# Other ring sizes and other weights in the order of an attention stage

**Profile.** One profiled execution on the slowest core, in us unless ns is written; L12 is line 12 of the kernel. 1 busy time (PEld: TensorE's weight loads), 2 busy tenths in 40 slices (PEclk: granted clock), 3 DMA queues, 4 the chain that ended last, 5 costly groups with the idle time before them and its releaser, 6 DMA issues. The chain is left out here.

```text
span 1946.9 us, 37065 instructions
## 1 busy us (share of the span) xinstructions
PE 1836.1 (94%) x13224; PEld 967.9 (50%) x13224; DVE 1658.6 (85%) x2905; ACT 1384.2 (71%) x2739; POOL 243.4 (13%) x219
## 2 busy tenths in 40 slices
PE   7847999999999999999999999999999997979998
PEld 4525443443544444354544445445444424658886
DVE  5977999999998999999899999999999901648886
ACT  3422666668786888888788888877888895765653
POOL 4730000000000000000000000000000002754442
PEclk9975999999998999999999999999999998999999
DMA  5863000000103000000300000010000004212330
GB/s 172 240 176 86 19 19 19 19 19 1 29 2 91 10 10 10 10 11 2 83 18 10 10 10 7 7 51 18 2 2 2 2 2 147 76 52 98 108 108 33
DMA packets 58668, 87.05 MB, mean 45 GB/s; under 512 B 9412, under 2 KB 31428, under 8 KB 58504
## 3 DMA queue, kind: packets, MB, share of 16 engines
q1 hardware_dynamic: 58504, 84.83, 14.9%
HBM read 58.19 MB, written 20.97 MB: 41 GB/s over the span
## 5 line engine op out<-in xcount | busy, mean ns | idle before, releaser
L968 DVE TENSOR_REDUCE mx<-banks 128x1 f32<-128x512 f32 (+3 forms) x2304 | 1317.0, 638 | 74.8 <-PE banks L876 54.2
L938 ACT ACTIVATE prob<-banks 128x512 f32<-128x512 f32 (+3 forms) x2304 | 1121.7, 592 | 260.8 <-PE banks L860 183.3
L876 PE MATMUL banks<-k_aug,q_aug 48*128 48x512 f32 (+3 forms) x2304 | 716.0, 443 | 36.1 <-POOL later_h L1006 29.6
L860 PE MATMUL banks<-q_aug,k_aug 52*128 52x512 f32 (+3 forms) x2304 | 718.7, 442 | 18.5 <-DMA q_aug<-small_rows 6.9
L860 PEld LDWEIGHTS banks<-q_aug,k_aug 52*128 52x128 f32 x2304 | 337.6, 190 | 512.5 <-ACT prob L938 406.2
L913 PE MATMUL banks<-prob,v_all 128*17 128x512 f32 (+3 forms) x4608 | 577.6, 574 | 0.4 <-ACT prob L938 0.4
L876 PEld LDWEIGHTS banks<-k_aug,q_aug 48*128 48x128 f32 x2304 | 341.1, 192 | 106.8 <-ACT prob L938 31.9
L1015 POOL CAST nm_p<-nm 128x16 fp32r<-128x16 f32 x32 | 6.8, 212 | 1386.1 <-DVE nm L974 1386.1
L913 PEld LDWEIGHTS banks<-prob,v_all 128*17 128x17 f32 x4608 | 76.8, 95 | 176.6 <-issue 136.3
L884 PEld LDWEIGHTS banks<-id_h,later_h 64*128 64x128 f32 x1024 | 133.8, 196 | 4.0
L867 PEld LDWEIGHTS banks<-later_h,id_h 64*128 64x128 f32 x1024 | 133.3, 195 | 4.5
(11 more groups left out here) (117 smaller groups left out, 1442.9 us busy)
## 6 DMA issues: line engine op xcount, KB each, us to landing
parts_scratch<-p SPq DMA_DIRECT2D x64, 256.0 KB, 4.2
w_s<-in_w SPq DMA_DIRECT2D x16, 1024.0 KB, 5.3
xs<-in_x SPq DMA_DIRECT2D x16, 512.0 KB, 4.5
q_aug<-parts_scratch SPq DMA_DIRECT2D x64, 128.0 KB, 2.5
k_aug<-parts_scratch SPq DMA_DIRECT2D x64, 128.0 KB
cs<-in_rope SPq DMA_DIRECT2D x8, 512.0 KB, 5.7
q_aug<-parts_scratch SPq DMA_DIRECT2D x64, 64.0 KB, 2.6
k_aug<-parts_scratch SPq DMA_DIRECT2D x64, 64.0 KB
```

The lines of the kernel that those rows point to most:

```text
L860: mm = nc.tensor.matmul(bank(to)[:, q0:CW], keys, q_aug[rows, n % QRING, b, q0:CW], start=True, stop=True)
L876: mm = nc.tensor.matmul(bank(to)[:, 0:width], q_aug[rows, n % QRING, b, t * P:(t + 1) * P], k_aug[rows, b, key_slot(n, kc)[0], 0:width], s ...
L938: nc.scalar.activation(prob[:, s % PROBS, j, q0:CW], bank(from_bank)[:, q0:CW], ACT.Exp, scale=float(HD) ** -0.5).then_inc(act_read, 1)
L968: nc.vector.tensor_reduce(mx[:, n % QRING, r, b, t, kc:kc + 1], bank(from_bank)[:, 0:unit_width(i)], AX_X, ALU.max).then_inc(dve_read, 1)
```

**Starting point.**

| | us |
|---|---|
| median of three runs | 1948.73 |
| lowest, highest | 1938.71, 1950.59 |
| the profiled execution's own time | 1948.73 |
| its span | 1946.9 |
| TensorE busy in the span | 1836.1 |
| VectorE busy | 1658.6 |
| ScalarE busy | 1384.2 |
| GpSimd busy | 243.4 |
| mean granted TensorE clock | 0.959 |

**Task.**

```python
h = _layernorm(x) * (1 + ca) + sa
q, k, v = [shape_heads(h @ W.T) for W in (Wq, Wk, Wv)]       # 16 heads of 16
q, k = rope(q), rope(k)
scores = einsum('bhqd,bhkd->bhqk', q, k) * scale + causal_mask
attn = softmax(scores, axis=-1)
out = einsum('bhqk,bhkd->bhqd', attn, v) ... @ Wo.T
x = x + ga * out
...
```

**Patch.** Ten constants are changed; no other line is. `k_aug`, `q_aug` and `prob` take their sizes from the first three, and the issued order of instructions on all engines follows from all of them.

```diff
-KRING = 12
-QRING = 5
-PROBS = 6
+KRING = 14
+QRING = 6
+PROBS = 4
 LEAD = 160
 FETCH = 3
...
-PACE = 4.19
-MOST_BIAS, SMALL_BIAS = -313.9, 854.4
-BOTH_ACT, BOTH_BIAS = 0.50, -323.3
-VALUES_BIAS, VALUES_STEP, VALUES_AGAIN = 1469.3, 94.7, 2514.5
+PACE = 9.83
+MOST_BIAS, SMALL_BIAS = -576.1, 1084.0
+BOTH_ACT, BOTH_BIAS = 0.16, -586.5
+VALUES_BIAS, VALUES_STEP, VALUES_AGAIN = 2742.3, 329.2, 1804.9
```

**Forecast.** It took VectorE and TensorE as nearly full until the last maximum, with only VectorE idle time to gain. Rings minus 8, weights minus 9 and four slots plus 5 made minus 12 us: 1937 us, range 1912 to 1962.

**Outcome.** New time over old: 1.0056, so slower.

The changed kernel takes 1958.29 us (median of eight runs, 1954.59 to 1959.45); the kernel before, on the same chip, 1949.55 us (1938.71 to 1953.25). The ratio is 1.0056 with a 95% interval of 1.0041 to 1.0070: about 9 us slower by these medians, 11 us by the ratio. One further execution of the changed kernel took 3176.85 us; it is in none of these numbers, and nothing on record says why. The profiled execution of after took 1959.48 us, 10.8 us more than that of before.

What follows compares the result with a forecast made beforehand.

Steps and rivals of the forecast that it cites:

- Four slots cost 5 us: Attention stage: only four probability slots tie each exponential to a product four steps back; plus 5 us.
- strongest opposing case: Attention: values products come at uncontrollable times, costing TensorE 0.05 us in each of 576 steps; 1977 us; slower by over 1% 0.16.
- New weights win 9 us by filling VectorE: Attention: weighing VectorE's backlog 0.84 instead of 0.50 and TensorE's lost time more cuts the other 40 us of waits; minus 9.
- Larger key and query rings win 8 us at the ends of head groups: Head-group ends, 15 us lost: 14 key slots bring two more chunks earlier, six query slots help; minus 8 us.
- The tail is unchanged: After the last maximum: the last task's exponentials, about 70 us with ScalarE full, are not shortened by the change.
- The gain can only be VectorE idle time: Attention stage: the same work is issued in another order, so only VectorE's waits, 53.7 us for TensorE, can shrink.

**Why the prediction was wrong.**

The main cause of the 0.56% loss is the cut from six probability slots to four, through the order that it forces on the engines. Made alone, that cut took 1977.4 us against 1945.6 us of the kernel before, a ratio of 1.0173 (1.0112 to 1.0234). The order planned for four slots, run on a buffer with six, took 1981.6 us, ratio 1.0180, so it is the order and not, as far as can be measured, a wait for a slot. The larger rings and the new weights together win about two thirds of it back. Neither of them is what the changed kernel loses by: with the old weights put back it took a ratio of 1.0127, with the key and query rings put back 1.0150, and both are slower than its 1.0056.

The parts do not add up, however. The new weights alone, with six slots and the old rings, took 1.0062, as much as the full change. The run that would settle the share of the slots within the full change, the changed kernel with six probability slots put back, was not made. For its order `plan()` returns a length of 1439.3 us, against 1448.8 us for the changed kernel and 1433.5 us for the kernel before.

- **Four slots cost 5 us: mis-sized, and the failed step.** The prediction saw the cost as exponentials tied to a product four steps back. Made alone, the cut measured 34 us (0.0173 times 1945.6; 22 to 46 by the interval), and the tie at run time costs nothing that can be measured. With four slots `plan()` has to refuse a score for want of a slot about twice as often (218 decisions instead of 116) and makes 1192 instead of 1438 pairs of a score and a maximum, which feed ScalarE and VectorE together. (Such counts alone do not rank the kernels: the weights alone have 1558 pairs and 88 refusals and are slower than the kernel before.) ScalarE then makes 244 to 246 exponentials in a steady 150 us instead of 251 or 252; in the full change it makes 246 to 249. The prediction's strongest opposing case was that the values products come at times that the order can't choose and cost TensorE 29 us. That is near the size of four slots alone (TensorE's busy time rose by 21.5 us), but the values products themselves did not get longer (577.6 us busy before, 575.6 us with four slots), and for the full change its 1977 us lay 19 us too high.
- **New weights win 9 us by filling VectorE: wrong mechanism, and the sign depends on the rings.** The weights alone, at six slots, took 1959.7 us, ratio 1.0062, a loss of 12 us. A clear win shows only beside four slots and the larger rings: these with the old weights took a ratio of 1.0127, with the new ones 1.0056. Nor did the weights fill VectorE: its idle time before maxima went from 74.8 to 87.7 us with the weights alone and to 77.5 us in the full change.
- **Larger key and query rings win 8 us at the ends of head groups: right in direction, with the wrong slots in front.** Without them the changed kernel has a ratio of 1.0150, with them 1.0056, a win of about 18 us. Executions of the two at a mean granted clock of 0.959 to 0.960 are 11 to 14 us apart, so part of the win goes with a higher clock. With the old weights and four slots the same step goes from 1.0173 to 1.0127, about 9 us, which is within the intervals. With the key ring at 14 and the query ring at 5 the changed kernel is at 1.0130: the query slot carried most, where the prediction had put the key slots first. At the group ends VectorE's busy time in 25 us did rise, from 19.9 and 19.6 to 23.6 and 23.2 us, but it fell from 23.5 to 19.5 and 18.6 us at two places in between, where it now waits for products that mask a tile of maxima.
- **The tail is unchanged: it isn't.** The prediction took the last stretch as the exponentials of one task, about 70 us with a full ScalarE. It holds every exponential that is left over when the last maximum is done: 149 before and 163 after, where the last task has 128. The longer tail is 7.2 of the 9.9 us by which the last score came later. The sum counted VectorE's idle time alone, though the balance between the engines is paid for in the tail.
- **The gain can only be VectorE idle time: incomplete.** ScalarE's idle time before exponentials, 260.8 us, looked harmless as VectorE was fuller. It rose to 297.8 us, and as the attention ends in a stretch that only ScalarE fills, part of it came back as tail.

How much of one more refusal goes to a later maximum and how much to the tail wasn't measured. In the full change the last maximum came 2.7 us later and the tail grew by 7.2 us; with four slots alone these are 16.2 and 8.9 us.

**What to carry to other kernels.**

Where a fixed order of several engines is planned ahead, a buffer's size can act through the order alone, without any wait for the buffer; look for the moments at which the planner has to refuse the work that feeds two engines. An engine with idle time isn't free when the run ends with that engine alone: count what it has left over when the other one finishes, times its cost. Here the length that `plan()` returns was a usable guide to the ranking: 1433.5 us before, 1440.8 with the weights alone, 1448.8 in the full change, 1454.3 without the larger rings, 1457.0 with the old weights and 1458.4 with four slots alone; the measured ratios follow it (1, 1.0062, 1.0056, 1.0150, 1.0127, 1.0173) but not between neighbours up to 8 us apart.

The ranking is closer where executions at the same mean granted TensorE clock are compared. At 0.963 the kernel before took 1941.7 and 1942.4 us, the weights alone 1950.4 and 1951.5, the full change 1956 to 1961, all three rings with the old weights 1969.0 and four slots alone 1971.3. These are losses of about 9, 17, 27 and 29 us, where the planned lengths differ by 7.3, 15.3, 23.5 and 24.9 us. By this comparison, which rests on one or two executions of most kernels, the order of the full change costs about 17 us. It shows as 9 to 11 us because the kernel before mostly ran at a lower clock than that, its profiled execution at 0.959.

**What the runs showed that was not expected.**

A fall of TensorE's clock can come at the end of a head group, and not in the same place in every kernel. Among the profiled executions the lowest granted clock of a 25 us stretch between 550 and 1400 us was 0.77 before, 0.52 with the weights alone, 0.73 with four slots alone, 0.73 in the changed kernel with both rings set back, 0.83 with the order of four slots on six and 0.85 with the query ring alone set back; with 14 key and 6 query slots it was 0.93 in both kernels profiled. TensorE was busy for most of these stretches: 25.0 of 25 us in the one at 0.52, where the clock had fallen to 0.50 at about 1290 us, after 2 us of narrow masked products. The times of one kernel follow the mean granted clock: the kernel before took 1941.0 us at 0.965 and 1953.4 us at 0.955, the weights alone 1950.4 us at 0.963 and 1967.4 us at 0.954. Among the executions that give the medians the clock of the changed kernel hardly moved, and its times spread by 4.9 us, against 14.5 us before and 17.1 us with the weights alone. That the two rings remove the falls is suggested by these eight profiles, not shown by a run made for it.
